# Smaller first chunks, x requested one chunk ahead, and rings counted in blocks in a graph layer with experts

### What is the reference?

```python
def _L0_gnn_ref(cur, incidence_m):
    mask = incidence_m > 0
    head = jax.lax.stop_gradient(mask.astype(incidence_m.dtype))
    head = head / jnp.maximum(jnp.sqrt(jnp.sum(head * head, axis=-1, keepdims=True)), EPS)
    inc = incidence_m + head
    edge_fea = inc @ cur
    edge_degree = jnp.sum(inc, axis=-1, keepdims=True)
    return edge_fea / edge_degree
...
x = x + _L0_gnn_ref(_layernorm(x, axis=-1), adj)
x = x + _L0_ffn_ref(_layernorm(x, axis=-1)[None], ...)[0]
```

### What does the change do?

The 32 blocks of the shared stage come as six chunks of two blocks and five of four, instead of two, seven times four, and two. The queue asks for x of chunk k + 1 ahead of the adjacency of chunk k. The rings keep their bytes, but are counted in blocks, so a small chunk takes only the space that it fills. The warm-up has 24 matmuls instead of 32, and the small loads of gates and biases are issued behind chunk 7 instead of 5.

```diff
-RING = 3
-ADJ_RING = 6
-X_RING = 4
+RING = 12
+ADJ_RING = 24
+X_RING = 16
...
-X_BLOCKS = [2, 4, 4, 4, 4, 4, 4, 4, 2]
+X_BLOCKS = [2] * 6 + [4] * 5
...
+UNIT = SHARED * P
+FIRST_UNIT = [sum(SIZE[:s]) // UNIT for s in range(len(STEPS) + 1)]
+
+def place(s, units):
+    first = FIRST_UNIT[s] % units
+    assert first * UNIT + SIZE[s] <= units * UNIT
+    return slice(first * UNIT, first * UNIT + SIZE[s])
+
+def steps_to_free(s, units):
+    return min(n for n in range(s + 1) if FIRST_UNIT[n] >= FIRST_UNIT[s + 1] - units)
...
-OTHERS_AFTER = 5
-WARM_UP = 32
+OTHERS_AFTER = 7
+W_FROM = 2
+WARM_UP = 24
...
+        def chunks_to_free(end):
+            return min(n for n in range(X_CHUNKS + 1) if FIRST_UNIT[n] >= end - X_RING)
...
             def load_adj(s, source):
-                if s >= ADJ_RING:
-                    sp.wait_ge(adj_lo_ready, s - ADJ_RING + 1)
-                    sp.wait_ge(mask_ready, s - ADJ_RING + 1)
+                over = steps_to_free(s, ADJ_RING)
+                if over:
+                    sp.wait_ge(adj_lo_ready, over)
+                    sp.wait_ge(mask_ready, over)
                 sp.dma_start(arrived(s), source).then_inc(adj_landed[s], 16)
...
+            def load_x(k):
+                over = chunks_to_free(FIRST_UNIT[k + 1])
+                if over:
+                    sp.wait_ge(xn_lo_ready, over)
+                sp.dma_start(x_landing(k), x_all[:, row_pairs_of(k), :]).then_inc(x_landed[k], 16)
+
+            load_x(0)
             for k in range(X_CHUNKS):
-                if k >= X_RING:
-                    sp.wait_ge(xn_lo_ready, k - X_RING + 1)
-                sp.dma_start(x_landing(k), x_all[:, row_pairs_of(k), :]).then_inc(x_landed[k], 16)
+                if k + 1 < X_CHUNKS:
+                    load_x(k + 1)
                 first, blocks, _ = STEPS[k]
                 load_adj(k, adj_shared[:, first * SHARED * P:(first + blocks) * SHARED * P])
...
-                if s >= RING:
-                    act.wait_ge(step_done, s - RING + 1)
+                if steps_to_free(s, RING):
+                    act.wait_ge(step_done, steps_to_free(s, RING))
```

More of the change, by code:

```diff
@@ L60 @@
 STAT = 3
-AHEAD_FROM = 0
-X_BLOCKS = [2, 4, 4, 4, 4, 4, 4, 4, 2]
+X_BLOCKS = [2] * 6 + [4] * 5
 SHARED = 2
@@ L136, in sem @@
             return ctx.enter_context(nc.semaphore(name))
-        x_in = sb("x_in", [P, X_RING, STEP])
-        adj_in = sb("adj_in", [P, ADJ_RING, STEP])
+        x_in = sb("x_in", [P, X_RING * D])
+        adj_in = sb("adj_in", [P, ADJ_RING * UNIT])
         xn_hi = sb("xn_hi", [P, J, DX], F32R)
         xn_lo = sb("xn_lo", [P, J, D], F32R)
-        adj_hi = sb("adj_hi", [P, RING, STEP], F32R)
-        adj_lo = sb("adj_lo", [P, RING, STEP], F32R)
-        mask = sb("mask", [P, RING, STEP], F32R)
+        adj_hi = sb("adj_hi", [P, RING * UNIT], F32R)
+        adj_lo = sb("adj_lo", [P, RING * UNIT], F32R)
+        mask = sb("mask", [P, RING * UNIT], F32R)
         w_hi = sb("w_hi", [P, DH, E * D], F32R)
@@ L290, in arrived, with x_place @@
         def arrived(s):
-            return adj_in[:, s % ADJ_RING, 0:SIZE[s]]
+            return adj_in[:, place(s, ADJ_RING)]
         def in_ring(t, s):
-            return t[:, s % RING, 0:SIZE[s]]
+            return t[:, place(s, RING)]
+        def x_place(k):
+            first, blocks, _ = STEPS[k]
+            return slice(first % X_RING * D, (first % X_RING + blocks) * D)
+        def chunks_to_free(end):
+            return min(n for n in range(X_CHUNKS + 1) if FIRST_UNIT[n] >= end - X_RING)
         def x_chunk(k):
-            pairs = x_in[:, k % X_RING, 0:STEPS[k][1] * D]
-            return pairs.rearrange("p (c d t) -> p c t d", d=D, t=ROW_PAIR)
+            return x_in[:, x_place(k)].rearrange("p (c d t) -> p c t d", d=D, t=ROW_PAIR)
         def x_rows(t, k):
@@ L303, in x_landing @@
         def x_landing(k):
-            return x_in[:, k % X_RING, 0:STEPS[k][1] * D].rearrange("p (c e) -> p c e", e=D * ROW_PAIR)
+            return x_in[:, x_place(k)].rearrange("p (c e) -> p c e", e=D * ROW_PAIR)
         def row_pairs_of(k):
@@ L325, in w_place @@
         def w_place(k):
-            return x_in[:, (X_CHUNKS - X_RING + k) % X_RING, :]
+            return x_in[:, k * STEP:(k + 1) * STEP]
         def w_quarter(t, k):
@@ L362, in _ @@
                 load_adj(X_CHUNKS + i, adj_late[i])
[L363 to L367, removed]
+                if W_FROM <= i < W_FROM + W_QUARTERS:
+                    q = i - W_FROM
+                    sp.wait_ge(xn_lo_ready, chunks_to_free(J + (q + 1) * STEP // D))
                     sp.dma_start(w_place(q), w_quarter(w_exp, q)).then_inc(w_landed[q], 16)
@@ L604, in masks @@
                 dve.wait_ge(adj_landed[s], 16)
-                if s >= RING:
-                    dve.wait_ge(step_done, s - RING + 1)
+                if steps_to_free(s, RING):
+                    dve.wait_ge(step_done, steps_to_free(s, RING))
                 nc.vector.tensor_scalar(in_ring(mask, s), arrived(s), 0.0, None, ALU.is_gt).then_inc(mask_ready, 1)
@@ L810, in _ @@
             statistics_x(0)
+            statistics_x(1)
             drain_stages = (degrees, sums, add_aggregate, statistics, variances)
@@ L815, in _ @@
                     k = t - FIRST_TICK
-                    if k <= AHEAD_FROM and k + 1 < X_CHUNKS:
-                        statistics_x(k + 1)
                     masks(k)
                     low(k)
-                    if k >= AHEAD_FROM and k + 2 < X_CHUNKS:
+                    if k + 2 < X_CHUNKS:
                         statistics_x(k + 2)
@@ L862, in tile @@
             def tile(s, j, n, g):
-                at = slice(n * P, (n + 1) * P)
-                a_hi, a_lo, m = (t[:, s % RING, at] for t in (adj_hi, adj_lo, mask))
+                at = slice(place(s, RING).start + n * P, place(s, RING).start + (n + 1) * P)
+                a_hi, a_lo, m = (t[:, at] for t in (adj_hi, adj_lo, mask))
                 x_hi, x_lo = xn_hi[:, j, :], xn_lo[:, j, :]
```

### What did one profiled run look like?

The page is one execution under the profiler, slowest core; times in us unless marked ns, Lnnn a source line. Parts: engine busy times, 40 slices in busy tenths (PEclk is TensorE's granted clock), DMA queues, the critical chain, the costliest instruction groups (busy, mean ns, idle before and its releaser), DMA issues.

```text
span 120.0 us, 2400 instructions; the slowest of 8 cores (119.0 to 120.0 us)
## 1 busy us (share of the span) xinstructions
PE 110.9 (92%) x785; PEld 99.1 (83%) x785; DVE 87.8 (73%) x154; ACT 59.6 (50%) x101; POOL 41.3 (34%) x65
## 2 busy tenths in 40 slices
PE   3999099999999999999999899999999999999980
PEld 1333099999999999999999899989898899888870
DVE  1206798799969759928689799779995573576792
ACT  4254779979699997329599501630530011101200
POOL 5135389588789646501415500002200200020000
PEclk9999959999999999999999999999999999999999
DMA  2999989979998998999700000000000002000101
GB/s 36 238 224 284 329 231 212 276 158 270 266 271 206 305 277 204 407 283 337 275 16 5 0 0 0 0 8 0 0 0 0 0 0 90 5 0 0 48 1 44
DMA packets 5485, 15.92 MB, mean 133 GB/s; under 512 B 984, under 2 KB 1496, under 8 KB 5472
## 3 DMA queue, kind: packets, MB, share of 16 engines
q1 hardware_dynamic: 5472, 15.76, 46.6%
HBM read 15.23 MB, written 0.52 MB: 131 GB/s over the span
## 4 chain that ended last, share of the span: by engine, by line
PE 58%; ACT 10%; DMA 8%; issue 8%; POOL 6%; DVE 5%; SPq 1%; DVEq 0%; ACTq 0%; POOLq 0%
PE bank L930 14%; PE bank L868 10%; PE bank L870 9%; PE bank L869 9%; DMA x_in<-x_all 8%; PE bank L872 6%; PE bank L873 6%; ACT scratch L495 3%; ACT w_hi L489 2%; PE bank L927 2%; ACT x_in L470 2%; POOL inv_norm L428 2%; ACT adj_hi L461 2%; POOL rstd L403 2%; POOL count_least L425 1%
## 5 line engine op out<-in xcount | busy, mean ns | idle before, releaser
L868 PE MATMUL bank<-xn_hi,adj_hi 128*128 128x258 f32 x128 | 37.3, 291 | 3.3 <-DVE xn_lo L600 3.2
L870 PE MATMUL bank<-xn_hi,adj_lo 128*128 128x258 f32 x128 | 36.5, 285 | 0.0
L869 PE MATMUL bank<-xn_lo,adj_hi 128*128 128x256 f32 x128 | 36.3, 284 | 0.0
L868 PEld LDWEIGHTS bank<-xn_hi,adj_hi 128*128 128x128 f32 x128 | 24.5, 192 | 4.4 <-issue 4.1
L872 PE MATMUL bank<-xn_hi,mask 128*128 128x258 f32 x96 | 27.5, 286 | 0.0
L873 PE MATMUL bank<-xn_lo,mask 128*128 128x256 f32 x96 | 27.2, 284 | 0.0
L869 PEld LDWEIGHTS bank<-xn_lo,adj_hi 128*128 128x128 f32 x128 | 24.6, 192 | 0.3
L870 PEld LDWEIGHTS bank<-xn_hi,adj_lo 128*128 128x128 f32 x128 | 24.6, 192 | 0.0
L461 ACT ACTIVATE adj_hi<-adj_in 128x1024 fp32r<-128x1024 f32 (+1 forms) x17 | 17.1, 1004 | 14.5 <-DVE adj_in L634 4.9
L616 DVE TENSOR_TENSOR adj_lo<-adj_in,adj_hi 128x1024 fp32r<-128x1024 f32 (+1 forms) x17 | 21.0, 1235 | 0.7 <-ACT adj_hi L461 0.5
L470 ACT ACTIVATE x_in<-x_in,shift,rstd 128x256 f32<-128x256 f32 x32 | 17.4, 618 | 5.6 <-POOL shift L405 5.6
(11 more groups left out here) (85 smaller groups left out, 140.7 us busy)
## 6 DMA issues: line engine op xcount, KB each, us to landing
adj_in<-adj_late SPq DMA_DIRECT2D x8, 512.0 KB, 9.3
x_in<-x_all SPq DMA_DIRECT2D x7, 512.0 KB, 6.7
adj_in<-adj_shared SPq DMA_DIRECT2D x7, 512.0 KB, 7.5
x_in<-w_exp SPq DMA_DIRECT2D x4, 512.0 KB, 10.2
x_in<-x_all SPq DMA_DIRECT2D x2, 256.0 KB, 4.3
adj_in<-adj_shared SPq DMA_DIRECT2D x2, 256.0 KB, 5.0
x<-x_own SPq DMA_DIRECT2D x1, 512.0 KB, 7.5
out<-x SPq DMA_DIRECT2D x4, 128.0 KB, 2.2
```

Source lines behind the costliest of these rows:

```text
L868: nc.tensor.matmul(agg[g][:, 0:DX], a_hi, x_hi, start=start, stop=False)
L869: nc.tensor.matmul(agg[g][:, 0:D], a_hi, x_lo, start=False, stop=False)
L870: mm = nc.tensor.matmul(agg[g][:, 0:DX], a_lo, x_hi, start=False, stop=stop)
```

### What were the times without the change?

| | before |
|---|---|
| median of 3 runs | 121.54 us (121.5 to 121.86) |
| the profiled execution's own time | 121.5 us |
| its span (slowest core) | 120.0 us |
| TensorE matmul busy | 110.9 us, 92% |
| VectorE busy | 87.8 us, 73% |
| ScalarE busy | 59.6 us, 50% |
| GpSimd busy | 41.3 us, 34% |
| HBM read | 15.23 MB |

### What was predicted before the run?

After the opening the kernel was taken to be bound by TensorE. A 3.6 us lead at block 12, less 0.4 for late adjacency and weights, gave 121.5 - 3.2 = 118.3 us, between 116.6 and 120.8.

### Faster or slower?

The kernel now needs 1.1% less time.

The changed kernel takes 120.5 us (median of 20 runs, 120.11 to 121.78), the kernel before 122.05 us in the runs beside it (120.84 to 122.89): a ratio of 0.9887, 95% interval 0.9864 to 0.9911, about 1.4 us faster. The forecast was 3.2 us.

A forecast was written before the change was run, and what follows sets the result against it.

The forecast's parts named there:

- the change brings the first useful matmul forward: Opening: with two-block chunks TensorE's first real matmul starts at about 10.3 us, against 14.91 before.
- the lead at block 12: Start of the first four-block chunk: 27.9 us instead of 31.5, a lead of 3.6 us.
- TensorE was to start 0.3 us after VectorE begins the first xn_lo: Opening: the first xn_lo comes near 10 us and TensorE starts at about 10.3.
- 0.4 us behind the warm-up matmuls: Opening: TensorE starts right behind the 24 warm-up matmuls, some 0.4 us after them instead of 3.05.
- foreseen every 2.6 us: Six small chunks: one about every 2.6 us, so block 10 starts at 10.3 + 5 x 2.6 = 23.3.
- 4.6: Between block 10 and the first four-block chunk: the latter follows some 4.6 us later, at 27.9.
- the slow-clock stretch of the opening: Opening: the stretch at granted clock 0.70 should go too, as TensorE starts right behind the warm-up.
- a pause of about 2 us ahead of the first four-block chunk: Between the last small chunk and block 12: TensorE has a gap of about 2 us.
- 0.4 us was allowed for late data: Behind the opening: 0.4 us taken off the lead for late adjacency and weights, transfers running nearly without pause until 57 us.
- The strongest way to a slower kernel: Small chunks: GpSimd takes 3.5 us on each, block 12 starts at 32.4, kernel takes 122.4 us; slower had chance 0.11.

### Why was the prediction right about the opening and wrong about the size?

- That the change brings the first useful matmul forward was right: on the slowest core it came at 10.90 us, against 10.3 foreseen and 14.91 before. The small chunks alone don't explain it. With the order of the requests changed alone in the kernel before, the start moved from 14.70 to 12.70 us on the mean of the cores, yet the time was 0.4% longer, as TensorE then waited 2.35 to 2.95 us for the second chunk and lost its full clock behind that wait on seven of eight cores. On the eighth the span was 117.5 us, as good as after the change. After the change, with small chunks, this wait is 0.7 us at most.
- The step that failed is the largest term of the sum, the lead at block 12, the first block of a four-block chunk. It was put at 3.6 us, from 31.5 down to 27.9, and was 2.1: from 31.37 to 29.27 us on the slowest cores, from 30.88 to 28.76 on the mean of all cores. 0.6 us went at the start. TensorE was to start 0.3 us after VectorE begins the first xn_lo, while before it followed by 0.82 us (14.09 to 14.91); it was 0.84 again (10.06 to 10.90). It was also to start 0.4 us behind the warm-up matmuls; the pause there was 0.98 to 3.01 us. 0.5 us went in the small chunks, foreseen every 2.6 us: they came every (24.41 - 10.90) / 5 = 2.70, the first of them after 3.18. 0.3 us went ahead of the first four-block chunk, which came 4.86 us behind block 10 instead of 4.6.
- A second step failed with it: that the slow-clock stretch of the opening (0.70 of the full clock from 15 to 20 us on the slowest core before) "should go too". It did go there, as all eight cores now have 1.00 in that stretch, but the lower clock came back elsewhere. The text foresaw a pause of about 2 us ahead of the first four-block chunk and priced it as a pause only. It was 2.24 to 2.26 us on four cores; on three of them the clock fell behind it, from 1.00 to between 0.66 and 0.75 in the 30 to 35 us stretch, and four blocks took 6.36 us instead of 4.84. Two other cores paused 3.0 us before the first useful matmul and had a granted clock of 0.66 from 10 to 15 us. That cost them little: they began block 12 at 29.22 and 28.93 us, and their spans are 117.3 and 117.0 us.
- 0.4 us was allowed for late data. On the slowest core it was 1.04 us in the shared stage alone: the adjacency of chunk 9 (counted from 0) stood in the queue behind an x that waited for ring space, and ScalarE could begin with it only at 38.36 us, with the DMA engines only 66 to 78% busy in the ten microseconds before 35.
- A gain that the sum doesn't have partly made up for this: before, TensorE waited 0.55 to 0.56 us on every core for a matmul in the late steps (that of inv_diag, at 69.15 us on the slowest core); after the change six of eight cores don't wait there. What brings it is open.
- The strongest way to a slower kernel, GpSimd needing its 3.5 us for every small chunk, didn't happen: such a chunk took it 2.0 us (12.90 to 14.92) to 3.0 us (15.63 to 18.63), and ScalarE waited for it 0.8 us in all.

The main cause of the outcome: the opening gives a lead of only 2.1 us at block 12, and afterwards slow cores lose another 1 to 1.5 us of it, some by the clock behind the new pause, others by adjacency held back in the queue. In the profiled execution the slowest core's span fell by 1.2 us (120.0 to 118.8); of the 2.0 us that this lacks of the forecast, 1.5 are missing in the lead, and 0.6 are late data beyond the 0.4 allowed. Because the slowest core sets the time, taking away one handicap alone left the other (ratios 0.9854 and 0.9835, whose intervals overlap that of the change, 0.9887). With matmuls on zeros in the pause and the adjacency asked for first from chunk 6 on, both together, the kernel took 119.1 us, a ratio of 0.9761 (0.9718 to 0.9803), by which it is 2.9 us under before. That this lies near the forecast 3.2 is in part luck: the lead at block 12 was still 2.0 us (28.85 on the mean of the cores), and the wait of 0.56 us in the late steps was gone on every core. What share each handicap has in the time of the changed kernel is not settled: it varies from run to run which core is the slowest, and in 7 of the 20 runs it was one with a full clock (in 2 more such a core shares the longest span).

### What carries over to other kernels?

A pause of TensorE has two prices: its own length, and what the clock takes behind it; where a pause can't be removed, matmuls on zeros in it can keep the second from being paid (six of them kept the clock at 1.00 on all eight cores here). In a queue that is served in order, a request that waits for ring space holds back everything behind it, so a request that could go at once belongs ahead of one that must wait. A start brought forward is worth only what the next wait leaves of it: price the supply behind it, and the clock, as well. With several cores, cost each core's handicaps apart: a cure for one shows little while another core has the other.

### What did the runs show of the hardware?

Pauses of nearly the same length did not have the same effect. The clock fell behind pauses of 2.24, 2.25 and 2.26 us on cores 1, 2 and 4 of the changed kernel, and not behind one of 2.25 us on core 5 of the same execution. With the order of the requests alone, it fell behind waits of 2.35 to 2.95 us on seven cores and not behind one of 2.58 us on the eighth. Which core keeps its clock changes from run to run: the mean granted clock of a core lay at 0.993 or above in 86 of 160 core records of the changed kernel (mean span 117.3 us) and below in the others (118.0 us).
